# Constant matmuls on TensorE ahead of two groups of projections and behind early blocks of row maxima

## The chip, the cores and the metric

The kernel runs on one core of one Trainium2 chip. A core has TensorE (PE, matmuls, with its weight loads shown apart as PEld), VectorE (DVE), ScalarE (ACT), GpSimd (POOL) and SyncE (SP, which issues DMAs). Each engine works off its own list of instructions in order and waits on semaphores. TensorE writes to PSUM, eight banks of 128 x 512 floats, and the other engines read from there. The metric is the device time of one execution in microseconds (us). TensorE's clock has two levels here, 1.2 and 2.4 GHz; the profile calls them a granted clock of 0.50 and 1.00.

## The reference

Tokens: 2 sequences of 1024, 128 wide. A feed-forward part with a shared expert and 32 routed ones, attention with 16 heads of 8, and the feed-forward part again:

```python
x = x + 0.5 * ffn(layernorm(x))
x = x + attn(layernorm(x))
x = x + 0.5 * ffn(layernorm(x))

# attn: qkv = x @ W_qkv_v.T @ W_qkv_u.T ; heads of 8
scores = einsum('bhtd,bhsd->bhts', q, k) * scale
y = einsum('bhts,bhsd->bhtd', softmax(scores), v)
y = y @ W_o_v.T @ W_o_u.T

# ffn: shared swiglu + the one expert that argmax(x @ gate_w) names, its input scaled by sigmoid(max)
```

## The kernel before

Every engine has its own hand-written program, so what follows is an order in the code and no scheduler's choice. The tokens are 16 tiles of 128, or four quads of four tiles. The program is `ffn(0)`, `attention()`, `ffn(1)`. The change lies in TensorE's part of `attention()`, lines 1418 to 1580, which goes as follows.

- The rest of the first shared expert (`sh_late`, lines 1274 and 1285).
- First sequence, `sequence_rows(0)`: transposes of normalised rows (line 1202). They wait for `xn_ready` from VectorE (lines 825 to 846: sum, statistics, an inverse root in small steps, then three of four tiles' rows) and for `xn_act_ready` from ScalarE (line 631, the fourth tile's rows). ScalarE copies the result to `xnT`.
- `project_qk(0)` to `(3)` (line 1434: f32, 128x512 each, in banks 4 to 7) and `project_v(0)`, `(1)` (line 1440, banks 2 and 3).
- ScalarE, VectorE and GpSimd split q and k in three bf16 parts (`part0` line 731, `rest_sb` lines 1101 and 585, `part1` line 738, `part2` line 591). SyncE stores the parts to DRAM (lines 432 and 437) and, once the first sequence's are there, loads them back stacked as `q_stack` and `k_stack` (lines 450 and 452), twelve DMAs a stack.
- VectorE then normalises the second sequence; TensorE does `sequence_rows(1)` and `project_qk(4)` to `(7)`.
- Row maxima ahead of the main loop: 24 blocks (`MBLOCKS` 16 + `AHEAD` 8). `max_scores(j, part)`, line 1482, is two bf16 matmuls of 512 columns that use 48 of the array's 128 rows. They fill `pair[j % 2]` (two banks), which VectorE reads with one `TENSOR_REDUCE` (line 1118). Block j waits until block j - 2 has been read. Behind blocks 8 and 9 stand `project_v(2)` and `(3)`.
- The main loop over 16 units of 8 chunks: per half chunk one block of maxima, two matmuls of scores (line 1494, 51 rows) with exponentials on ScalarE (line 778), and the weighing of the values (line 1505, 128 rows, 32 columns of the array each). There are 256 blocks of maxima in all. A unit waits for its maxima, which reach the stacks over `m_parts`, `m_transpose` and a DMA.

In VectorE's program the 256 reductions stand in one row, with only a unit's closing normalisation between them.

Of the kernel before, what the change touches and what calls it, by code (L numbers as in the profile page):

```python
# [13 lines left out]
P = 128  # L14
# [127 lines left out]
def at_least(eng, sem, value):  # L142

    if not isinstance(value, int) or value > 0:
        eng.wait_ge(sem, value)


def build(nc, x_in, w_qkv_v, w_qkv_ut, w_o_v, w_o_ut, gate_w, sh_gate, sh_up, sh_down, r_gate, r_up, r_down, out):
# [9 lines left out]
    with ExitStack() as ctx:  # L158
        def sb(name, shape, dt=F32):
            return ctx.enter_context(nc.sbuf_tensor(name, shape, dt))  # L160

        def sem(name):
            return ctx.enter_context(nc.semaphore(name))
# [9 lines left out]
        bank = [pair[i // 2][:, i % 2 * BANK:(i % 2 + 1) * BANK] for i in range(4)]  # L173
# [18 lines left out]
        before = sb("before", [P, P], BF16)  # L192
        onesb = sb("onesb", [P, P], BF16)
# [124 lines left out]
        part0_sb = sem("part0_sb")  # L318
# [872 lines left out]
        def _(pe):  # L1191
# [106 lines left out]
            def ffn(n):  # L1298
# [114 lines left out]
                for j in range(TURNS - 4, TURNS):  # L1413
                    if j + 1 < TURNS:
                        h_transpose(j + 1, j + 1)
                    down(j, j, e[j - TURNS + 12])

            def attention():

                pe.wait_ge(y_done, TURNS)  # L1420
# [4 lines left out]
                def sequence_rows(b):  # L1425
                    for g in (2 * b, 2 * b + 1):
                        at_least(pe, xnT_ready, QUADS + g - 1)
                        transpose_rows(1, g, bank[g % 2])
# [8 lines left out]
                def project_v(i):  # L1437
                    for c in range(4):
                        t = 4 * i + c
                        ins = nc.tensor.matmul(v_bank(i)[:, c * P:(c + 1) * P], xnT[:, t * P:(t + 1) * P],  # L1440
                                               w_qkv[:, 2 * P:3 * P], start=True, stop=True)
                    ins.then_inc(v_ps, 1)

                pe.wait_ge(shh_sb, 2 * QUADS)
                sequence_rows(0)
                pe.wait_ge(weights_sb, 1)
# [2 lines left out]
                pe.wait_ge(shy_added, QUADS)  # L1449
                project_v(0)  # L1450
                project_v(1)
                sequence_rows(1)
                for i in range(4, 8):
                    project_qk(i)
# [18 lines left out]
                def max_scores(j, part):  # L1473

                    u, (h, t) = j // MBLOCKS, max_block(j % MBLOCKS)
                    g, half, a, l = GROUP_OF[u], HALF_OF[u], h // 2, h % 2
                    rows, r = slice(HALF * a, HALF * a + QK_ROWS), g % STACKS
                    if part == 0:
                        if j % MBLOCKS == 0 and half == 0:
                            pe.wait_ge(stack_loaded[r], 16 * 12 * (g // STACKS + 1))  # L1480
                        at_least(pe, smax_read, j - 1)
                    ins = nc.tensor.matmul(pair[j % 2][:, part * BANK:(part + 1) * BANK], q_stack[r][rows, half, l, t * P:(t + 1) * P],  # L1482
                                           k_stack[r][rows, l, part * BANK:(part + 1) * BANK], start=True, stop=True)
                    if part == 1:
                        ins.then_inc(smax_ps, 1)
# [78 lines left out]
                for j in range(MBLOCKS):  # L1564
                    for part in range(2):
                        max_scores(j, part)
                    if j in (8, 9):
                        pe.wait_ge(part0_sb, j - 1)
                        project_v(j - 6)
                pe.wait_ge(v_act_sb, 2)  # L1570
                for j in range(MBLOCKS, MBLOCKS + AHEAD):
                    for part in range(2):
                        max_scores(j, part)
                    if j == MBLOCKS + 2:
                        m_transpose(0)
                for u in range(UNITS):
# [4 lines left out]

            ffn(0)
            attention()
            ffn(1)

# [24 lines left out]
```

## Time and profile before

| what | us |
|---|---|
| median of 3 runs | 625.03 |
| lowest, highest | 625.02, 626.34 |
| span of the profiled execution, first to last instruction | 633.2 |
| TensorE busy in it | 549.9 (87%) |
| VectorE busy in it | 463.5 (73%) |
| ScalarE busy in it | 385.9 (61%) |
| mean granted clock of TensorE | 0.927 |

The profiled execution has no time of its own besides its span, which is 8.2 us above the median of the timed runs. Durations and starts below are in the frame of that execution, counted from its first instruction. The length that the timeline gives a matmul holds the way through the array; two matmuls behind each other start closer together than that, and the distance of their starts is what TensorE is held for.

### The profile page before, as it was taken

To read this page: it belongs to the slowest core of one execution; us is meant where nothing else is said; L and a number is where in the kernel's file an instruction comes from. 1 tells how busy PE (TensorE), PEld (TensorE's weight loads), DVE (VectorE), ACT (ScalarE), POOL (GpSimd) and SP (SyncE) were. 2 spreads that over 40 slices of the span, in tenths; PEclk is the share of its full clock that TensorE was granted. 3 is DMA by queue.
4 is the path that set the end of the run, shared out by engine and by line. 5 is a ranking of instruction groups with operands and counts; after the bars stand their busy time and mean duration, and the time that the engine had idled before them with its cause. 6 is when DMAs were issued, how large, how long until landed. Compare 5 with 4: busy or idle time off the path is not lost.

```text
span 633.2 us, 13827 instructions
## 1 busy us (share of the span) xinstructions
PE 549.9 (87%) x4594; PEld 218.0 (34%) x4594; DVE 463.5 (73%) x869; ACT 385.9 (61%) x831; POOL 148.1 (23%) x238
## 2 busy tenths in 40 slices
PE   3767999944789999999999999999999985799991
PEld 3435444422221222222222222222224444534541
DVE  5942444456578999999999999999996584534442
ACT  2501344313504999999999999999997742134440
POOL 2275344524500000000000000000000043215542
PEclk9986999987755999999999999999999997989996
DMA  8995222122331000101001010000000000111113
GB/s 270 352 363 162 76 86 86 47 73 101 121 127 50 2 3 1 52 3 50 4 5 49 2 53 3 2 2 3 2 2 2 3 26 27 33 39 55 52 39 143
DMA packets 39280, 40.70 MB, mean 64 GB/s; under 512 B 5193, under 2 KB 33502, under 8 KB 39216
## 3 DMA queue, kind: packets, MB, share of 16 engines
q1 hardware_dynamic: 36144, 35.58, 18.0%
q0 software_dynamic: 3072, 4.28, 2.0%
q8 instruction: 38, 0.62, 0.4%
q14 instruction: 26, 0.21, 0.1%
HBM read 26.85 MB, written 14.88 MB: 66 GB/s over the span
## 4 chain that ended last, share of the span: by engine, by line
PE 70%; DVE 12%; issue 5%; DMA 4%; ACT 4%; another core or an unknown queue 2%; POOL 1%; SPq 0%; POOLq 0%; ACTq 0%; DVEq 0%
PE bank L1505 22%; PE pair L1482 18%; PE pair L1366 8%; PE bank L1383 5%; DVE rowmax L1118 4%; PE pair L1375 3%; DMA xe<-rows 2%; ACT oT L791 2%; PE bank L1354 2%; PE bank L1494 1%; PE bank L1515 1%; PE bank L1274 1%; PE pair L1210 1%; PE bank L1434 1%
## 5 line engine op out<-in xcount | busy, mean ns | idle before, releaser
L1118 DVE TENSOR_REDUCE rowmax<-pair 128x1 f32<-128x1024 f32 x256 | 294.6, 1216 | 15.7 <-PE pair L1482 15.6
L778 ACT ACTIVATE arena<-bank 128x512 f32<-128x512 f32 x500 | 271.1, 597 | 30.8 <-PE bank L1494 23.6
L1482 PE MATMUL pair<-k_stack,q_stack 48*128 48x512 bf16 x512 | 162.7, 403 | 11.0 <-DVE rowmax L1118 9.9
L1505 PE MATMUL bank<-arena 128*32 128x256 f32 x2048 | 161.4, 393 | 3.1 <-ACT oT L791 0.7
L1494 PE MATMUL bank<-q_stack,k_stack 51*128 51x512 bf16 x500 | 152.2, 387 | 0.4 <-ACT arena L778 0.4
L1064 DVE TENSOR_TENSOR arena<-pair,arena 128x256 f32<-128x256 f32 x64 | 39.5, 617 | 73.5 <-ACT arena L685 59.2
L549 POOL DMA_INDIRECT y<-yb,slot_token x64 | 62.9, 983 | 88.3 <-ACT yb L690 69.6
L1505 PEld LDWEIGHTS bank<-arena 128*32 128x32 f32 x2048 | 43.4, 108 | 98.5 <-issue 63.5
L1366 PE MATMUL pair<-w_exp,xeT 128*64 x128 | 68.4, 617 | 0.8 <-ACT xeT L680 0.8
L1482 PEld LDWEIGHTS pair<-k_stack,q_stack 48*128 48x128 bf16 x512 | 28.4, 95 | 117.7 <-DVE rowmax L1118 83.7
L1368 PE MATMUL pair<-w_exp,xeT 128*64 128x512 f32 x128 | 68.4, 617 | 0.0
L540 POOL DMA_INDIRECT rows<-xn,slot_i x32 | 31.0, 969 | 77.9 <-DVE slot_i L982 69.1
L690 ACT ACTIVATE yb<-bank 128x128 f32<-128x128 f32 x64 | 17.7, 277 | 48.9 <-PE bank L1385 45.3
L685 ACT ACTIVATE arena<-pair 128x256 f32<-128x256 f32 x64 | 24.5, 383 | 31.4 <-PE pair L1368 31.3
L1383 PE MATMUL bank<-w_exp,arena 128*64 x256 | 41.7, 285 | 0.3 <-issue 0.3
L1385 PE MATMUL bank<-w_exp,arena 128*64 128x128 f32 x256 | 41.7, 285 | 0.0
L567 POOL COPY arena<-v_all 128x288 f32<-128x288 f32 x16 | 8.1, 509 | 128.8 <-PE bank L1505 128.8
L576 POOL TENSOR_TENSOR mpart<-zeros,rowmax 128x16 bf16<-128x16 f32 x16 | 3.5, 222 | 146.2 <-DVE rowmax L1118 146.2
L1494 PEld LDWEIGHTS bank<-q_stack,k_stack 51*128 51x128 bf16 x500 | 30.2, 94 | 11.7 <-ACT arena L778 5.5
L1202 PE MATMUL pair<-identf,xn 128*128 128x128 f32 x48 | 9.6, 351 | 27.3 <-DVE xn L846 20.7
L1375 PEld LDWEIGHTS pair<-identf,arena 128*128 128x128 f32 x128 | 12.9, 141 | 49.6 <-DVE arena L1064 33.5
L1383 PEld LDWEIGHTS bank<-w_exp,arena 128*64 128x64 f32 x256 | 26.2, 136 | 10.0 <-issue 6.3
(197 smaller groups left out, 594.0 us busy)
## 6 DMA issues: line engine op xcount, KB each, us to landing
xe<-rows SPq DMA_DIRECT2D x64, 66.0 KB
w_exp<-in_r_gate SPq DMA_DIRECT2D x4, 1024.0 KB
w_exp<-in_r_up SPq DMA_DIRECT2D x4, 1024.0 KB
w_exp<-in_r_down SPq DMA_DIRECT2D x4, 1024.0 KB
rows<-q_stack SPq DMA_DIRECT2D x1, 2112.0 KB, 8.6
rows<-empty_row SPq DMA_DIRECT2D x32, 66.0 KB
q_stack<-y SPq DMA_DIRECT2D x8, 256.0 KB, 3.7
q_parts<-arena SPq DMA_DIRECT2D x12, 128.0 KB, 2.1
```

What stands on the lines that cost most here:

```text
L549: nc.gpsimd.indirect_dma_start(y_dram[n], bass.IndirectOffsetOnAxis(slot_token[:, r:r + 1].bitcast(U32), 0), yb[r % 4][:, :], None, bounds ...
L778: nc.scalar.activation(prob[c % 2 * GH + head_of(u, c, k)], ring_bank("score", STEPS * u + i), ACT.Exp, scale=SCALE).then_inc(prob_ready, 1)
L1064: nc.vector.tensor_tensor(h_sb[r % 2].rearrange("p (c i) -> p i c", c=2), by_pair(bank[r % 2][:, INNER:2 * INNER]), by_pair(silu_sb[r % 2] ...
L1118: nc.vector.tensor_reduce(rowmax[u % 2][:, m:m + 1], pair[j % 2][:, :], AX_X, ALU.max).then_inc(smax_read, 1)
L1366: nc.tensor.matmul(bank[r % 2][0:PAGE, :], xeT[r % 2][:, 0:PAGE], w_exp[:, bass.ds(e, 2 * INNER)], start=True, stop=True)
L1368: nc.tensor.matmul(bank[r % 2][PAGE:P, :], xeT[r % 2][:, PAGE:P], w_exp[:, j * WROW:j * WROW + 2 * INNER], start=True, stop=True).then_inc ...
L1375: ins = nc.tensor.transpose(bank[2 + r % 2][:, c * P:(c + 1) * P], h_sb[r % 2][:, c * P:(c + 1) * P], identf[:, :])
L1383: nc.tensor.matmul(bank[(4, 7)[r % 2]][0:PAGE, 0:P], hT_sb[r % 2][:, c * P:c * P + PAGE], w_exp[:, bass.ds(e + at, P)], start=(c == 0), st ...
L1385: ins = nc.tensor.matmul(bank[(4, 7)[r % 2]][PAGE:P, 0:P], hT_sb[r % 2][:, c * P + PAGE:(c + 1) * P], w_exp[:, j * WROW + at:j * WROW + at ...
L1482: ins = nc.tensor.matmul(pair[j % 2][:, part * BANK:(part + 1) * BANK], q_stack[r][rows, half, l, t * P:(t + 1) * P], k_stack[r][rows, l, ...
L1494: nc.tensor.matmul(ring_bank("score", i), k_stack[r][rows, l, c * P:(c + 1) * P], q_stack[r][rows, half, l, :], start=True, stop=True).the ...
L1505: ins = nc.tensor.matmul(bank[6][32 * h:32 * (h + 1), cols], v_grp[u % 2][:, c, h, :], prob[c % 2 * GH + h][:, cols], start=(c == 0 and w ...
```

## The change

A helper `keep_busy(b, count)` issues `count` bf16 matmuls of the constants `onesb` (weights) and `before` (repeated four times, 512 columns), 128 rows high, into bank `b`. Nobody reads the result; the next real user of the bank overwrites it. It is called in three kinds of places:

- 24 into bank 2 ahead of the wait of `sequence_rows(0)`, and 40 into bank 0 ahead of `sequence_rows(1)`;
- one into bank 5 behind each of blocks 2 to 15, ahead of `project_v(2)` and `(3)` where these stand. Since bank 5 held `project_qk(5)`'s result, TensorE first waits at block 2 for `part0_sb` to reach 6;
- one into bank 5 behind each of blocks 16 to 23.

```diff
+            def keep_busy(b, count):
+
+                for _ in range(count):
+                    nc.tensor.matmul(b, onesb[:, :], before[:, :].unsqueeze(1).broadcast_to([P, 4, P]), start=True, stop=True)
+
             def attention():
...
+                keep_busy(bank[2], 24)
                 pe.wait_ge(shh_sb, 2 * QUADS)
                 sequence_rows(0)
...
                 project_v(0)
                 project_v(1)
+                keep_busy(bank[0], 40)
                 sequence_rows(1)
...
                 for j in range(MBLOCKS):
                     for part in range(2):
                         max_scores(j, part)
+                    if j == 2:
+                        pe.wait_ge(part0_sb, 6)
+                    if j >= 2:
+                        keep_busy(bank[5], 1)
                     if j in (8, 9):
                         pe.wait_ge(part0_sb, j - 1)
                         project_v(j - 6)
...
                 for j in range(MBLOCKS, MBLOCKS + AHEAD):
                     for part in range(2):
                         max_scores(j, part)
+                    keep_busy(bank[5], 1)
                     if j == MBLOCKS + 2:
                         m_transpose(0)
```

TensorE's list from the end of the shared expert (L1285) to the second sequence's projections. Here `pair<-before,onesb` is the helper's matmul, and L1202 are the transposes that wait for normalised rows:

```order
 L1285 MATMUL pair<-w_sh,arena 128x128 x8
+L1421 MATMUL pair<-before,onesb 128x512 x24
 L1202 MATMUL pair<-identf,xn 128x128 x8
-L1434 MATMUL bank<-xnT,w_qkv 128x512 x4
-L1440 MATMUL pair<-w_qkv,xnT 128x128 x8
+L1439 MATMUL bank<-xnT,w_qkv 128x512 x4
+L1445 MATMUL pair<-w_qkv,xnT 128x128 x8
+L1421 MATMUL pair<-before,onesb 128x512 x40
 L1202 MATMUL pair<-identf,xn 128x128 x8
```

Nothing changes its place; 24 matmuls stand ahead of the first wait for rows, and 40 ahead of the second. Lines from 1421 on are shifted by five.

TensorE's list of before from the second sequence's projections to the matmul that turns the first unit's maxima (L1521):

```order
L1434 MATMUL bank<-xnT,w_qkv 128x512 x4
L1482 MATMUL pair<-k_stack,q_stack 128x512 x18
L1440 MATMUL bank<-w_qkv,xnT 128x128 x4
L1482 MATMUL pair<-k_stack,q_stack 128x512 x2
L1440 MATMUL bank<-w_qkv,xnT 128x128 x4
L1482 MATMUL pair<-k_stack,q_stack 128x512 x18
L1521 MATMUL bank<-identb,mpart 128x128
```

The same stretch of the changed kernel, from the seventh block of maxima on (L1489 are the maxima, L1445 is `project_v`):

```order
L1489 MATMUL pair<-k_stack,q_stack 128x512 x2
L1421 MATMUL bank<-before,onesb 128x512
L1489 MATMUL pair<-k_stack,q_stack 128x512 x2
L1421 MATMUL bank<-before,onesb 128x512
L1445 MATMUL bank<-w_qkv,xnT 128x128 x4
L1489 MATMUL pair<-k_stack,q_stack 128x512 x2
L1421 MATMUL bank<-before,onesb 128x512
L1445 MATMUL bank<-w_qkv,xnT 128x128 x4
```

Every block of two matmuls now has a third one behind it, 22 in all, and the order of the others is kept. The lists of VectorE, ScalarE and SyncE are the same as before.

## Rows read from the trace of the kernel before

**Rows 1.** The page, 40 slices of the span: granted clock in tenths

```profile
PEclk9986999987755999999999999999999997989996
```

**Rows 2.** Windows: us, busy time (x count) of each engine, granted clock, DMA, GB/s

```profile
184.00:198.00 14.00, 12.22 (x25) 1.65 (x25) 13.94 (x13) 1.77 (x3) 1.09 (x5) 0.50 0.10 28
198.00:207.00 9.00, 8.43 (x49) 1.84 (x48) 7.39 (x7) 5.36 (x10) 0.00 (x0) 0.52 0.20 59
207.00:470.00 263.00, 256.70 (x2730) 71.68 (x2727) 259.75 (x249) 248.14 (x472) 21.69 (x84) 1.00 0.05 14
```

**Rows 3.** Windows of 2 us about the two waits and the first maxima

```profile
136.00:138.00 2.00, 0.00 (x0) 0.00 (x0) 1.86 (x15) 0.00 (x0) 0.00 (x0) 1.00 0.00 0
138.00:140.00 2.00, 0.00 (x0) 0.00 (x0) 1.66 (x12) 0.00 (x0) 0.00 (x0) 0.61 0.00 0
152.00:154.00 2.00, 0.00 (x0) 0.00 (x0) 1.97 (x4) 0.00 (x0) 2.00 (x3) 0.52 0.68 228
172.00:174.00 2.00, 1.37 (x3) 0.24 (x4) 2.00 (x3) 0.63 (x1) 2.00 (x3) 0.64 0.52 180
```

**Rows 4.** The chain that ended last: start, us, what (x merged)

```profile
150.43 1.66 DVE v_all L1108 x8
...
158.76 0.78 DVE xn L846 x3
```

**Rows 5.** TensorE's timeline: start, us, line, out<-in, form, count [idle before <-releaser]

```profile
129.30 1.88 PE L1274 MATMUL pair<-xnT,w_sh 128*128 128x512 f32 x4
132.59 2.05 PE L1285 MATMUL pair<-w_sh,arena 128*128 128x128 f32 x16 [1.41 <-DVE arena L887]
141.05 1.09 PE L1202 MATMUL pair<-identf,xn 128*128 128x128 f32 x4 [6.41 <-ACT xn L631]
142.38 1.09 PE L1202 MATMUL pair<-identf,xn 128*128 128x128 f32 x4 [0.23 <-issue]
...
147.69 1.95 PE L1440 MATMUL pair<-w_qkv,xnT 128*128 128x128 f32 x16
159.63 1.94 PE L1202 MATMUL pair<-identf,xn 128*128 128x128 f32 x8 [9.99 <-DVE xn L846]
...
167.17 0.61 PE L1482 MATMUL pair<-k_stack,q_stack 48*128 48x512 bf16 x4
...
170.23 0.60 PE L1482 MATMUL pair<-k_stack,q_stack 48*128 48x512 bf16 x2 [0.53 <-DVE rowmax L1118]
171.36 0.60 PE L1482 MATMUL pair<-k_stack,q_stack 48*128 48x512 bf16 x2 [0.53 <-DVE rowmax L1118]
...
194.90 2.19 PE L1482 MATMUL pair<-k_stack,q_stack 48*128 48x512 bf16 x4 [0.16 <-DVE rowmax L1118]
197.25 1.03 PE L1482 MATMUL pair<-k_stack,q_stack 48*128 48x512 bf16 x2 [0.15 <-DVE rowmax L1118]
```

**Rows 6.** One line's matmuls, 140 to 200 us: ns min/median/max, starts, form

```profile
L1482 PE MATMUL pair<-k_stack,q_stack x51: 376/606/631, 167.2 to 199.6; 48*128 48x512 bf16 x51
```

**Rows 7.** Groups by line, 126 to 160 us: xcount | busy us, mean ns | idle before

```profile
L1274 PE MATMUL pair<-xnT,w_sh 128*128 128x512 f32 x4 | 1.9, 593 | 0.0
```

**Rows 8.** VectorE's timeline of the row maxima, 166 to 215 us

```profile
167.81 10.45 DVE L1118 TENSOR_REDUCE rowmax<-pair 128x1 f32<-128x1024 f32 x9 [7.51 <-PE pair L1482]
180.00 1.22 DVE L1118 TENSOR_REDUCE rowmax<-pair 128x1 f32<-128x1024 f32 x1 [1.74 <-PE pair L1482]
182.97 21.29 DVE L1118 TENSOR_REDUCE rowmax<-pair 128x1 f32<-128x1024 f32 x18 [1.74 <-PE pair L1482]
205.86 1.23 DVE L1118 TENSOR_REDUCE rowmax<-pair 128x1 f32<-128x1024 f32 x1 [1.60 <-PE pair L1482]
207.41 8.01 DVE L1118 TENSOR_REDUCE rowmax<-pair 128x1 f32<-128x1024 f32 x7 [0.32 <-PE pair L1482]
```

**Rows 9.** SyncE's queue: the first stack's last load; then DMA issues of 160 to 200 us

```profile
163.66 0.29 SPq L452 DMA_DIRECT2D k_stack<-k_parts  x1
...
q_parts<-arena SPq DMA_DIRECT2D x6, 128.0 KB, 2.1
```

## The prediction

> **What bounds the kernel now.** I read the slices of the page first. The granted clock is below full in a few places, and one of them, slices 9 to 13 (some 127 to 206 us), is where the change works [rows 1]. The table of windows then says what bounds each stretch. From 207 to 470 us VectorE is busy 259.75 of 263 us, with its row maxima, at a full clock [rows 2]: the 256 reductions in a row are the bound, and whatever moves their start or takes a hole out of them should reach the end of the kernel nearly one for one. TensorE is busy 256.70 there and has no room to pull the loop in by itself. So the question is when the first reduction starts, and what holes the row has until 208.
>
> VectorE's timeline gives both [rows 8]. The first reduction starts at 167.81; there are holes of 1.74 and 1.74 us behind blocks 8 and 9, where TensorE does `project_v(2)` and `(3)`, and of 1.60 and 0.32 in the first unit of the loop. All four wait for maxima from TensorE. Between them the reductions follow at the pace of a block.
>
> The clock in that stretch: TensorE's two waits for rows are idle spells of 6.41 and 9.99 us [rows 5], and in each the clock goes from 1.00 to 0.50 (0.61 in 138 to 140, 0.52 in 152 to 154) [rows 3]. It came back while the projections ran, and fell once more at the first maxima (0.64 in 172 to 174) [rows 3], although TensorE never stood still there for longer than 0.53 us between blocks [rows 5]. It then stayed at 0.50 from 184 to 198 with TensorE busy 12.22 of 14 us [rows 2]. What ran there were matmuls of 48 rows. It came back only when the weighing with its 128 rows had begun, at the end of the window 198 to 207 [rows 2].
>
> **The change part by part.** Price of one constant matmul (512 columns, bf16), from maxima of the same columns: at full clock two take 0.60, one 0.376, so one more 0.60 - 0.376 = 0.22 us; at low clock 1.03 - 0.631 = 0.40 (the lengths of one are the least and the greatest of rows 6) [rows 5, 6]. An f32 matmul of 512 columns stands in the trace as two instructions, each of which is held for (1.88 - 0.59) / 3 = 0.43 at full clock [rows 5, 7], twice a bf16 one. By that a constant takes 0.21 and, at half the clock, 0.43. I take 0.22 and 0.43.
>
> First wait: TensorE is free at 132.59 + 2.05 = 134.64 and its clock is still 1.00 at 136 to 138 [rows 3, 5]. 24 x 0.22 = 5.3, so the constants end at 139.9, 1.1 us ahead of the rows at 141.05. They lie wholly in the idle spell and cost nothing. If the clock were low when they start, 24 x 0.43 = 10.3 would end at 145 and hold up the rows by 3.9; rows 3 exclude that for the first wait. What they buy: the second set of transposes still starts at 142.38, since it waits for VectorE's rows. From there to `project_v` at 147.69 TensorE now takes 5.31 us. At full clock this is 4 x 0.11 + 4 x 2 x 0.43 = 3.9 us (0.11 from the 16 short matmuls in 1.95 us) [rows 5]. Gain 1.4. The split of q and k hangs on it, and with it SyncE's stores and loads, and VectorE's copies at 150.43 [rows 4], behind which the second normalisation stands.
>
> Second wait: everything in it moves 1.4 earlier and keeps its length. 40 x 0.22 = 8.8 of an idle spell of 9.99 [rows 5]: free again, with 1.2 us left. From 159.63 to the first maxima at 167.17 TensorE takes 7.54 us now [rows 5]. At full clock: 0.8 until VectorE has the second quad's rows (three tiles in 0.78 [rows 4]), 0.4 of transposes and 4 x 2 x 0.43 = 3.44, 4.7 in all, so 2.8 less, and with the 1.4 TensorE would be ready 4.2 earlier, at 163.0.
>
> But the maxima need the first stack. Its last load is issued at 163.66 [rows 9]; a store of this queue landed 2.1 us after its issue [rows 9], so 165.8, and at the latest it was there at 167.17, when the maxima began without a wait. 1.4 earlier that is 164.4 to 165.8. The start of the reductions gains between 1.4 and 2.8; I take 2.4, near the short landing, since that last load moves only eight rows. Of the 4.2 us some 1.8 go into a new wait for the DMAs.
>
> New wait at block 2 for `part0_sb`: queued behind it on TensorE are all further blocks. ScalarE's copies of `project_qk(5)` move with the projections and end about 4 us ahead of their old time, ahead of block 2. Nothing.
>
> Blocks 2 to 23, 22 constants. At full clock a block is spaced 171.36 - 170.23 = 1.13 us, and two matmuls need 0.43, so 0.22 more is hidden; VectorE sets the pace [rows 5]. At low clock a block is spaced (197.25 - 194.90) / 2 = 1.18 [rows 5], and 2 x 0.43 + 0.43 = 1.28 (with 0.40 each, 1.20) is more than that: TensorE becomes the bound and each block costs 0.02 to 0.10 more. I take 0.10. So all depends on the clock, and here I go by rows 2 and 3: it fell with 48-row matmuls alone, and of three matmuls now one is full height. Moreover TensorE stands idle for some 1.8 us ahead of the maxima, and blocks 0 and 1 have no constant. I expect the clock to fall in the first blocks as before. It should come back at `project_v(2)`, where with the constants TensorE runs without a gap and mostly at full height; and as nothing changed in what follows, fall again before the main loop. Bounds: it never falls (below), or it never comes back (below).
>
> The sum of this case: start of the reductions -2.4; 16 blocks at low clock with a constant, +1.6; `project_v(2)` at low clock with its constant ahead of it, +0.4; the hole behind block 9 at partly full clock, -0.8 of 1.74; six blocks at full clock, 6 x 0.05 = -0.3; entry to the loop as before. Together -1.5: 631.7 of span against 633.2, and against the median of 625.03, **623.5**. I take differences of the profiled execution over to the median as they are.
>
> A rule of the Trainium skill speaks against my reading of the clock. The page "TensorE: Matmul & The Clock Gate", section "Why this matters for your kernels", says that TensorE holds its high clock as long as there are no long idle gaps between bursts. The trace disagrees in the first maxima, where gaps of 0.53 us went with the fall; the measurement decides. By that rule the constants in the two waits would be all that is needed, and the result is the rival H below.
>
> **The rivals.**
>
> H, the clock holds from the first wait to the main loop. For it: constants of full height in every block, and both idle spells filled. Against it: the short idle spell ahead of the maxima and the 48-row blocks that fell before. Sum: start -2.4, 18 blocks x 0.05 = -0.9, the two holes behind `project_v` -3.5 (at full clock a block, its constant and `project_v` are 0.43 + 0.22 + 0.9, which the reductions in hand cover), the holes at the loop's entry 1.60 + 0.32 = -1.9 [rows 8]. -8.7: 616.3.
>
> P, it falls in the first blocks, comes back at `project_v(2)` and then holds. -2.4 + 0.6 (six low blocks) + 0.4 - 0.8 - 0.65 (13 blocks) - 1.9 = -4.8: 620.3. Against it: the twelve blocks behind `project_v` are alike to those in which I expect the fall.
>
> S, the slower side: the clock falls in the waits in spite of the constants (the idle rest of 1.1 us and the wait between two sets of transposes do it), so the start gains nothing, and is low through all 24 blocks. Then each constant is on TensorE's bound: 22 x 0.10 = 2.2, and 2 x 0.4 behind blocks 8 and 9: +3.0, 628.0. The point from which it decides is the clock at the start of the maxima together with a lost first gain; with the first gain kept the same low clock gives 625.6, no change. The same engine at low clock could also meet the 40 constants: 40 x 0.43 = 17.2 against a spell of 9.99 would hold up the rows by 7. Rows 5 speak against it, since `project_v(1)` ran at full clock (16 in 1.95 us) just ahead.
>
> **How the numbers follow.** The main case 0.54, P 0.21, H 0.11, S 0.14. The point at which the clock changes is not the same in every run, and shifts each of these by a microsecond or so; the runs shown differ by 1.3. What a measurement can tell from no change is 0.2%, 1.25 us. The main case at -1.5 with its spread is half below that bound: 0.27 faster, 0.25 same, 0.02 slower. P and H are faster (0.32), S is 0.11 slower and 0.03 the same. So faster 0.59, same 0.28, slower 0.13. The range takes in H and the main case's upper end, and the milder part of S: 616.0 to 626.8.
>
> **What the changed profile would show.** First, constants at 134.6 to some 140 and 148 to 157, with the granted clock 1.00 to the start of the maxima; if it is 0.50 at the first projections, the -2.4 is wrong. Second, the first reduction at some 165.4, and ahead of it TensorE idle for DMAs; if it starts at 164 or less the stack's landing was priced too high. Third, the spacing of reductions: 1.28 where the clock is 0.50, 1.13 to 1.14 where it is 1.00; if the clock is 1.00 from the start of the maxima to 200, H was right. Fourth, the holes behind blocks 8 and 9: one of about 2.2 and one of about 1. Fifth, holes of together some 1.9 at the loop's entry, and a loop of the same length as before. The forecast fails if the clock holds in the blocks, or if the loop gives the gain back.

## The result and the profile after

The changed kernel takes 631.22 us (median of 5 runs, 628.73 to 631.80), the kernel before 625.98 on the same chip (median of 5, 625.02 to 628.03). The ratio is 1.0064, with a 95% interval of 1.0047 to 1.0082: the change makes the kernel slower by 0.64%, some 4 us. The forecast was 623.5 in a range of 616.0 to 626.8, and it was wrong in the sign.

The execution of the changed kernel that was profiled took 631.37 us, with a span of 629.6. By its span it would be shorter than the trace before the change (633.2), and this is a trap: that older trace is of an unusually long execution. The kernel before was profiled once more among the experiments (e1_before, 628.3 us, span 626.5), and its maxima start within 0.35 us of the old ones everywhere, the first at 167.53 and the last at 475.22, against 167.81 and 475.56. The other 6 us lie behind the maxima. e1_before's traced execution is in turn the slowest of its twelve runs (623.95 to 628.3), but in the stretches of the table below the two old traces agree to 0.12 us. The granted clock on the page of the later execution:

```profile
PEclk9986999997755999999999999999999999999996
```

and of the changed kernel:

```profile
PEclk9986999999775899999999999999999999899996
```

The 7 and the 8 in slices 34 and 36 of [rows 1] stand in neither; the changed kernel has one 8, in slice 35. So below, "before" is e1_before where traces are compared. Executions also differ by up to 2 us ahead of the place of the change, so starts are counted from VectorE's first normalised row of the first sequence (L846), which starts at 139.78 in e1_before and at 139.12 in the changed kernel.

The windows of the changed kernel (us, busy time of PE, PEld, DVE, ACT and POOL with counts, granted clock, DMA share, GB/s), which answer to [rows 2, 3]:

```profile
134.00:140.00 6.00, 5.28 (x25) 2.18 (x23) 5.49 (x34) 0.77 (x2) 0.00 (x0) 1.00 0.10 33
147.00:157.00 10.00, 9.13 (x45) 4.14 (x43) 9.06 (x43) 1.58 (x3) 4.55 (x5) 1.00 0.49 163
164.00:166.00 2.00, 0.84 (x4) 0.15 (x4) 0.56 (x1) 1.41 (x4) 1.84 (x3) 0.71 0.37 123
166.00:168.00 2.00, 1.28 (x3) 0.23 (x3) 2.00 (x3) 1.47 (x3) 2.00 (x2) 0.50 0.35 102
168.00:180.00 12.00, 12.00 (x30) 3.43 (x30) 8.36 (x7) 1.41 (x5) 2.30 (x3) 0.50 0.57 191
182.00:188.00 6.00, 5.24 (x20) 1.21 (x18) 5.28 (x5) 0.79 (x4) 0.00 (x0) 1.00 0.07 23
190.00:206.00 16.00, 15.54 (x51) 2.81 (x54) 13.64 (x12) 6.01 (x11) 0.85 (x4) 0.50 0.17 51
212.00:470.00 258.00, 252.16 (x2682) 70.47 (x2674) 255.15 (x245) 243.44 (x464) 21.23 (x83) 1.00 0.05 15
```

The two waits are filled and the clock stays at 1.00 through both. It falls at the first maxima, comes back for 182 to 188 and falls again. From 168 to 180 TensorE is busy all 12 us and VectorE only 8.36: the bound has changed over. TensorE's timeline (start, us, line, out<-in, form, count, idle before), which answers to [rows 5]:

```profile
133.93 5.34 PE L1421 MATMUL pair<-before,onesb 128*128 128x512 bf16 x24
140.23 0.63 PE L1202 MATMUL pair<-identf,xn 128*128 128x128 f32 x4 [0.95 <-ACT xn L631]
...
147.33 8.80 PE L1421 MATMUL pair<-before,onesb 128*128 128x512 bf16 x40
157.51 1.40 PE L1202 MATMUL pair<-identf,xn 128*128 128x128 f32 x8 [1.39 <-DVE xn L846]
158.83 3.70 PE L1439 MATMUL bank<-xnT,w_qkv 128*128 128x512 f32 x8
164.60 0.84 PE L1489 MATMUL pair<-k_stack,q_stack 48*128 48x512 bf16 x4 [2.07 <-DMA k_stack<-k_parts]
166.72 1.03 PE L1489 MATMUL pair<-k_stack,q_stack 48*128 48x512 bf16 x2 [1.28 <-DVE rowmax L1118]
167.68 0.61 PE L1421 MATMUL bank<-before,onesb 128*128 128x512 bf16 x1
168.22 1.03 PE L1489 MATMUL pair<-k_stack,q_stack 48*128 48x512 bf16 x2
169.19 0.61 PE L1421 MATMUL bank<-before,onesb 128*128 128x512 bf16 x1
169.73 1.03 PE L1489 MATMUL pair<-k_stack,q_stack 48*128 48x512 bf16 x2
```

Ahead of the first maxima TensorE now stands 2.07 us for the stack. With the first constant behind a block the waits are gone and a block takes 1.50 (166.72, 168.22, 169.73). VectorE's maxima, which answer to [rows 8]:

```profile
165.44 3.57 DVE L1118 TENSOR_REDUCE rowmax<-pair 128x1 f32<-128x1024 f32 x3 [7.26 <-PE pair L1489]
169.29 1.23 DVE L1118 TENSOR_REDUCE rowmax<-pair 128x1 f32<-128x1024 f32 x1 [0.28 <-PE pair L1489]
...
180.04 1.23 DVE L1118 TENSOR_REDUCE rowmax<-pair 128x1 f32<-128x1024 f32 x1 [1.99 <-PE pair L1489]
182.72 8.08 DVE L1118 TENSOR_REDUCE rowmax<-pair 128x1 f32<-128x1024 f32 x7 [1.46 <-PE pair L1489]
191.09 1.23 DVE L1118 TENSOR_REDUCE rowmax<-pair 128x1 f32<-128x1024 f32 x1 [0.28 <-PE pair L1489]
...
208.05 1.23 DVE L1118 TENSOR_REDUCE rowmax<-pair 128x1 f32<-128x1024 f32 x1 [1.60 <-PE pair L1489]
```

Each block at the low clock leaves VectorE a hole: thirteen times 0.28 in this trace, and once 0.39, a block's distance of 1.51 (once 1.61) in place of some 1.18.

### The profile page after: what moved, and what is told of

Same layout as the page of the kernel before. It is cut to its first block, busy times and chain, and to the rows that moved or that the text cites. A ratio compares the mean times of both kernels' runs of the same rounds, so it can differ in the third digit from the quotient of the medians.

```text
span 629.6 us, 13999 instructions
## 1 busy us (share of the span) xinstructions
PE 563.0 (89%) x4680; PEld 219.2 (35%) x4680; DVE 464.7 (74%) x869; ACT 386.0 (61%) x831; POOL 148.1 (24%) x238
## 3 DMA queue, kind: packets, MB, share of 16 engines
HBM read 26.85 MB, written 14.88 MB: 66 GB/s over the span
## 4 chain that ended last, share of the span: by engine, by line
PE 69%; DVE 9%; DMA 9%; issue 5%; ACT 3%; POOL 2%; SPq 2%; POOLq 0%; ACTq 0%; DVEq 0%
PE bank L1512 22%; PE pair L1489 21%; PE pair L1366 7%; DMA xe<-rows 4%; PE bank L1383 4%; PE pair L1375 2%; POOL rows L540 2%; DVE rowmax L1118 1%; PE bank L1354 1%; ACT oT L791 1%; PE bank L1421 1%; PE bank L1501 1%; PE bank L1522 1%; PE pair L1285 1%; DMA q_stack<-y 1%
## 5 line engine op out<-in xcount | busy, mean ns | idle before, releaser
L1489 PE MATMUL pair<-k_stack,q_stack 48*128 48x512 bf16 x512 | 162.6, 402 | 9.2 <-DVE rowmax L1118 6.5
L1489 PEld LDWEIGHTS pair<-k_stack,q_stack 48*128 48x128 bf16 x512 | 28.6, 95 | 108.6 <-DVE rowmax L1118 68.8
L1354 PE MATMUL bank<-identf,xe 128*128 128x128 f32 x64 | 19.7, 310 | 11.1 <-DMA xe<-rows 8.9
```

## Where the time went in every kernel

All kernels of this study, in the same four stretches read from VectorE's maxima. "Loads" is the issue of the first stack's first load (L450) and "first" the start of the first maximum, both counted from the first normalised row; then the distances of starts from the 1st to the 24th maximum, from there to the 31st (the loop's entry), and from the 31st to the 256th. "Store" is the length of the fifth of the six issues in the q stores' group (L437). All in us; ratios go against the kernel before on the same chip, with their 95% interval.

| kernel | loads | first | 1 to 24 | 24 to 31 | 31 to 256 | store | ratio |
|---|---|---|---|---|---|---|---|
| e1_before | 16.51 | 27.75 | 30.51 | 10.21 | 266.97 | 0.60 | 1.0004 [0.9989, 1.0019] |
| changed kernel | 15.78 | 26.32 | 34.80 | 10.62 | 266.97 | 1.11 | 1.0064 [1.0047, 1.0082] |
| e2_waits_only | 16.21 | 26.47 | 30.62 | 10.46 | 267.01 | 1.54 | 1.0005 [0.9992, 1.0019] |
| e3_blocks_only | 16.58 | 27.84 | 33.56 | 10.51 | 266.97 | 0.60 | 1.0081 [1.0058, 1.0104] |
| e5_rows48 | 16.32 | 27.19 | 31.55 | 10.06 | 266.97 | 1.65 | 1.0006 [0.9985, 1.0028] |
| e4_hold_all | 15.82 | 26.22 | 27.35 | 8.31 | 266.94 | 1.15 | 0.9922 [0.9900, 0.9945] |
| e6_hold_one | 16.19 | 26.51 | 32.55 | 11.26 | 266.94 | 1.53 | 1.0069 [1.0046, 1.0092] |
| e7_two_nobridge | 15.86 | 26.85 | 35.91 | 8.30 | 266.98 | 1.19 | two groups, below |
| e8_trim | 16.33 | 26.62 | 26.67 | 8.30 | 266.97 | 1.66 | 0.9912 [0.9886, 0.9939] |
| e9_first24 | 15.27 | 25.56 | 30.60 | 9.44 | 266.95 | 0.60 | 0.9961 [0.9945, 0.9976] |
| e10_f32 | 15.27 | 25.90 | 26.67 | 8.30 | 266.94 | 0.60 | 0.9902 [0.9879, 0.9926] |
| e11_waits_f32 | 15.27 | 25.83 | 30.60 | 9.46 | 266.94 | 0.60 | 0.9969 [0.9951, 0.9987] |

For the changed kernel the stretches give -1.43 + 4.29 + 0.41 = +3.3 us, of the +4.0 that the ratio is. Each row is one execution: those of e4 (618.43), e6 (627.44) and e8 (619.13) are the fastest of their kernel, and their stretches come out 1.4 to 2.5 us shorter in all than their ratios say. The loop's length is the same in all to 0.07, so what is won or lost ahead of it does reach its end.

## The experiments

**One part alone.** e1_before is the old kernel, e2 keeps the 64 constants of the waits, e3 keeps those behind blocks. As diffs against the changed kernel, e2 and then e3:

```diff
-                    if j == 2:
-                        pe.wait_ge(part0_sb, 6)
-                    if j >= 2:
-                        keep_busy(bank[5], 1)
...
-                    keep_busy(bank[5], 1)
```

```diff
-                keep_busy(bank[2], 24)
...
-                keep_busy(bank[0], 40)
```

> The kernel before, unchanged, timed against itself and profiled once more. Its earlier profiled execution had a span of 633.2 us, 8.2 above the median of the runs, while the changed kernel's had 629.6 beside a median of 631.2. Theory A (the change itself costs some 5 us, and the earlier profiled execution of the kernel before was a slow one outside the changed stretch): ratio 1.000, and a span near 624 to 626, with the stretch from the first row maximum's block 30 to the end some 6 us shorter than before and the first maxima where they were, 167 to 168. Rival B (the kernel before really has a span of 633 and the timed difference comes from outside): a span of 633 again.

> The 24 and 40 constants ahead of the two waits stay, the 22 behind the blocks of maxima go. Theory A (the waits' constants gain some 1.4 to 2.4 us at the first maximum, and the block constants lose it and more because TensorE becomes the bound at its low clock): first maximum some 2 us earlier than in the kernel before, blocks again 1.18 us apart at low clock, time 1.5 to 2.4 below the kernel before, ratio 0.996 to 0.998. Rival C (the waits' constants themselves cost time, for instance by what they do to the clock or the memory later on): ratio 1.002 or more.

> The 22 constants behind blocks 2 to 23 of maxima stay, those of the two waits go. Theory A: blocks 1.51 us apart at low clock against 1.18 in the kernel before, 16 to 20 of them at low clock, so 5 to 7 us more, less up to 1 where the clock comes back behind a projection of values; time 4 to 7 above the kernel before, ratio 1.006 to 1.011. Rival C: ratio within 0.2% of 1, with the loss of the change sitting in the waits.

Measured: 626.08, 626.00 and 630.37 us beside 626.14. So the loss is made behind blocks (+0.8%), as e3's expectation had it, and the constants in the waits bring nothing that can be told from zero, where 0.996 to 0.998 was expected, although their first maximum comes 1.28 earlier. That small gain has a reason in SyncE's queue. In e1_before:

```profile
148.39 3.83 SPq L437 DMA_DIRECT2D q_parts<-arena  x6
...
156.30 0.77 SPq L450 DMA_DIRECT2D q_stack<-q_parts  x1
```

and in e2_waits_only:

```profile
147.13 4.77 SPq L437 DMA_DIRECT2D q_parts<-arena  x6
...
155.97 0.77 SPq L450 DMA_DIRECT2D q_stack<-q_parts  x1
```

The stores start 1.25 earlier counted from the rows, and their six issues then take 0.94 longer, all of it in the fifth. At that moment the trace has a transfer that e1_before does not have there. The DMA queues of e2_waits_only from 149 to 151:

```profile
q8 instruction: 1, 0.02, 3.7%
```

This is a fetch of instructions (its one packet takes 1.19 us from 149.69, the fifth store's issue 1.54 from 149.72). On the same queue of e1_before the next one behind 127.5 us is at 177.4.

**The height of the constant.** e5_rows48 is the changed kernel with the constants behind blocks on 48 rows, as the maxima have them (from block 16 on in bank 6):

```diff
+            def keep_busy_rows(b):
+                rows = slice(0, QK_ROWS)
+                nc.tensor.matmul(b, onesb[rows, :], before[rows, :].unsqueeze(1).broadcast_to([QK_ROWS, 4, P]), start=True, stop=True)
...
-                        keep_busy(bank[5], 1)
+                        keep_busy_rows(bank[5])
...
-                    keep_busy(bank[5], 1)
+                    keep_busy_rows(bank[6])
```

> The changed kernel with its 22 block constants on rows 0 to 47 of the array in place of all 128 (those behind blocks 16 to 23 go to bank 6 for that); the constants of the two waits stay. Theory F (in the changed kernel a block at low clock took 1.51 us where three matmuls of 0.43 make 1.28, because a full-height matmul shares no time with its 48-row neighbours and its weights load only when they are through, 0.11 on either side): blocks at low clock 1.18 to 1.30 apart, first to last block some 4 us shorter than in the changed kernel, time near the kernel before, ratio 1.000 to 1.003. Rival G (the third matmul and its write to PSUM cost it whatever its height): blocks 1.5 apart, ratio 1.006 to 1.009. Under either the clock should fall in the blocks and not come back behind them before the main loop.

Measured: 626.52 beside 626.16. VectorE's maxima at the low clock:

```profile
181.22 10.69 DVE L1118 TENSOR_REDUCE rowmax<-pair 128x1 f32<-128x1024 f32 x9 [1.74 <-PE pair L1494]
192.29 10.63 DVE L1118 TENSOR_REDUCE rowmax<-pair 128x1 f32<-128x1024 f32 x9 [0.39 <-PE pair L1494]
```

Nine in 10.69, 1.19 each, at a granted clock of 0.50: just as without a constant, where it was 21.29 for eighteen [rows 8]. With 128 rows the block took 1.51, 0.32 more. Two things lie in this difference. Three matmuls of 0.43 behind each other are 1.28, more than 1.19, so some must run side by side, and TensorE's timeline shows it:

```profile
184.84 1.03 PE L1494 MATMUL pair<-k_stack,q_stack 48*128 48x512 bf16 x2 [0.19 <-DVE rowmax L1118]
185.67 0.63 PE L1426 MATMUL bank<-before,onesb 48*128 48x512 bf16 x1
185.98 0.61 PE L1494 MATMUL pair<-k_stack,q_stack 48*128 48x512 bf16 x1
186.10 0.63 PE L1426 MATMUL bank<-before,onesb 48*128 48x512 bf16 x1
186.38 0.63 PE L1494 MATMUL pair<-k_stack,q_stack 48*128 48x512 bf16 x1
```

The blocks of maxima alternate between rows 0 to 47 and 64 to 111 of the array (`max_block` and the slice in `max_scores`), and the 48-row constant stands on rows 0 to 47. It starts 0.12 behind a maximum of the other half (186.10, 185.98) and runs beside it; one on all 128 rows leaves no half free, so TensorE needs 1.28 at the least, 0.09 above 1.19. The other 0.23 is what a block with a full-height constant takes beyond 1.28, and that doesn't hang on this comparison: in the same trace a 48-row constant starts 0.43 behind a maximum on its own rows (185.67, the second of that pair having started at 185.25), while in the changed kernel the 128-row one starts 0.56 behind the second of its pair.

**More of it.** e4_hold_all tries to keep the clock: nine constants behind `project_qk(7)` as a bridge to the first maxima, two behind each block from block 0 on, and one in each of the first four half chunks of the loop.

```diff
                 sequence_rows(1)
...
+                keep_busy(bank[0], 9)
...
+                            if u == 0 and c < 2:
+                                keep_busy(bank[6], 1)
...
-                    if j == 2:
+                    if j == 0:
+                        keep_busy(bank[2], 2)
+                    if j == 1:
                         pe.wait_ge(part0_sb, 6)
-                    if j >= 2:
-                        keep_busy(bank[5], 1)
+                    if j >= 1:
+                        keep_busy(bank[5], 2)
...
-                    keep_busy(bank[5], 1)
+                    keep_busy(bank[5], 2)
```

> The changed kernel with more constants: nine behind the last projection of q and k (the wait for the first stack), two behind each of the 24 blocks (0 and 1 included), and one behind each half chunk of the first unit's chunks 0 and 1. Theory A (the loss is the low clock, at which a constant makes TensorE the bound; at full clock two maxima, two constants and the switches need about 1.1 us and hide under the 1.13 of a reduction): the granted clock stays 1.00 from the first wait into the main loop, the holes behind blocks 8 and 9 and at the entry of the loop shrink from some 5.4 us to under 1, and the time is 6 to 9 below the kernel before, ratio 0.986 to 0.991. Rival D (blocks at 48 rows bring the clock down whatever stands between): clock 0.50 in the blocks, each then some 1.9 us, time 10 to 15 above, ratio 1.016 to 1.024. Rival E (constants cost more than they give even at full clock, because of the switch between 48 and 128 rows): clock 1.00, blocks 1.2 to 1.3 apart, ratio 0.992 to 1.0.

Measured: 620.90 (618.43 to 621.80) beside 626.14. Its window over all blocks, and its TensorE at the first of them:

```profile
164.00:206.00 42.00, 41.37 (x245) 11.03 (x244) 40.04 (x36) 18.98 (x41) 7.53 (x15) 1.00 0.29 92
```

```profile
161.55 2.10 PE L1421 MATMUL pair<-before,onesb 128*128 128x512 bf16 x9
163.91 0.59 PE L1490 MATMUL pair<-k_stack,q_stack 48*128 48x512 bf16 x2 [0.25 <-DMA k_stack<-k_parts]
164.43 0.61 PE L1421 MATMUL pair<-before,onesb 128*128 128x512 bf16 x2
164.97 0.60 PE L1490 MATMUL pair<-k_stack,q_stack 48*128 48x512 bf16 x2
```

The clock is 1.00 all through, a pair of maxima, two constants and the two changes between them take 1.06, and VectorE's pace of 1.13 hides them. The ratio is just short of what was expected (0.986 to 0.991). The holes behind `project_v` and at the entry shrink to 0.40, 0.74 and 0.29, 1.4 in all where under 1 was expected, and the 1st to the 24th maximum take 27.35 us where they took 30.51; the entry is 1.90 shorter.

**Which part of that holds the clock.** e6_hold_one has the bridge and one constant per block, e7_two_nobridge two per block and no bridge, e8_trim is e4 without those behind blocks 8 and 9. The edits are to e4_hold_all:

```diff
@@ e6_hold_one: likewise for blocks 0 and 16 to 23 @@
-                        keep_busy(bank[5], 2)
+                        keep_busy(bank[5], 1)
@@ e7_two_nobridge @@
-                keep_busy(bank[0], 9)
@@ e8_trim @@
-                    if j >= 1:
+                    if j >= 1 and j not in (8, 9):
```

> e4_hold_all with one constant behind each block in place of two; the nine ahead of the maxima and those of the first unit stay. Theory A in the strict form (one full-height constant a block is too little, the second one is what held the clock): the clock falls within the first blocks, blocks at low clock 1.51 apart, time 3 to 6 above the kernel before, ratio 1.003 to 1.009. Rival H2 (the idle spell ahead of the maxima was what brought the clock down in the changed kernel): clock 1.00 throughout, time like e4_hold_all, ratio 0.990 to 0.994.

> e4_hold_all without the nine constants ahead of the maxima, so that TensorE stands idle some 2 us for the first stack; two constants behind each block stay. Theory A in the strict form: the clock holds or falls only by the idle spell; if it falls, a block with two constants takes 1.9 to 2.0 us at low clock until the clock is back, so 2 to 6 us more than e4_hold_all. Rival H2 (the idle spell is what counts): the clock falls at the start of the maxima in most runs, ratio 0.997 to 1.003. If it holds all the same, ratio 0.991 to 0.994.

> e4_hold_all without the two constants behind blocks 8 and 9, where the projection of values follows. In e4_hold_all those two blocks' followers came 1.62 and 1.96 us after them in place of 1.13. Expected: both spaced 1.13 to 1.35, so 0.8 to 1.3 us less than e4_hold_all, with the clock still 1.00; ratio 0.989 to 0.992. Rival: the clock falls behind them, and the time rises by 2 or more.

e6 measured 629.56 beside 626.16. Its TensorE where the clock falls:

```profile
171.10 0.60 PE L1490 MATMUL pair<-k_stack,q_stack 48*128 48x512 bf16 x2 [0.21 <-DVE rowmax L1118]
171.64 0.39 PE L1421 MATMUL bank<-before,onesb 128*128 128x512 bf16 x1
172.24 1.03 PE L1490 MATMUL pair<-k_stack,q_stack 48*128 48x512 bf16 x2 [0.21 <-DVE rowmax L1118]
173.20 0.61 PE L1421 MATMUL bank<-before,onesb 128*128 128x512 bf16 x1
173.74 1.03 PE L1490 MATMUL pair<-k_stack,q_stack 48*128 48x512 bf16 x2
```

The bridge carries the full clock into the blocks, and one constant per block loses it, with no gap above 0.54 us since the bridge. e7's ten runs fell into two groups, four of 618.79 to 620.73 and six of 627.94 to 632.06, with mean granted clocks of 0.978 to 0.981 and of 0.959 to 0.968. The profiled one, 629.19, is of the upper group, and there is no trace of the lower:

```profile
163.00:184.00 21.00, 20.40 (x48) 4.58 (x49) 11.27 (x10) 4.21 (x10) 5.80 (x6) 0.51 0.46 148
```

TensorE had waited 2.40 us for the stack, the clock fell at 163.5, and a block with two constants then took 1.93. All eighteen runs of the kernels with the bridge and two constants a block (e4, e8, e10) lie at 618.43 to 622.89, with mean clocks of 0.974 to 0.984. So the bridge decides whether the clock is there at the first maxima, and without it the kernel falls to either side from run to run. e8 measured 620.36 beside 626.16, no different from e4 within the intervals; its 1st to 24th maximum take 0.68 less, where 0.8 to 1.3 was expected: the followers of blocks 8 and 9 came 1.27 and 1.62 behind them, the second later than the 1.35 of the expectation. In its 42 us of blocks the clock is 1.00.

**The late store.** e9_first24 keeps only the 24 constants of the first wait. e10_f32 is e8_trim, and e11_waits_f32 is e2_waits_only, with the waits' constants as float32 products: the same time with half as many instructions.

```diff
+            def keep_busy_f32(b, count):
+                for _ in range(count):
+                    nc.tensor.matmul(b, identf[:, :], identf[:, :].unsqueeze(1).broadcast_to([P, 4, P]), start=True, stop=True)
...
-                keep_busy(bank[2], 24)
+                keep_busy_f32(bank[2], 6)
...
-                keep_busy(bank[0], 40)
+                keep_busy_f32(bank[0], 10)
```

> Only the 24 constant matmuls of the first wait are left, not the 40 ahead of the second half's projections and none behind blocks. Theory (the late fifth q store comes from an instruction fetch that the 64 constants together pull to 148 to 150 us, and nearly the whole gain ahead of the loop is made by the first wait's constants, as the first stack ends the wait behind the second half's projections): the fifth q store's issue takes 0.60 us as in e1_before, the first row maximum starts about 1.3 us earlier, counted from the normalised rows, than in e1_before, the blocks stand 1.18 apart at the low clock, the loop behind is as before, and the whole time is the same to 0.3% (ratio 0.997 to 1.001). Rival: the second half's projections, at the low clock in part, end after the first stack has landed, and then the first maximum is no more than 0.5 us earlier; or the fifth store is still above 1 us, and then the number of constants isn't what makes it late.

> e8_trim with the constants of the two waits as 6 and 10 products of float32 operands, which take about as long in all with half as many instructions. Theory (the instructions of the 64 constants pull a fetch to the fifth q store): the fifth store's issue falls from 1.66 in e8_trim to 0.60 us, the first row maximum comes 0.5 to 1.0 us earlier than in e8_trim, counted from the normalised rows, the clock stays at 1.00 through the blocks, and the ratio to the kernel before is 0.988 to 0.991 (e8_trim 0.991). Rival: the store stays above 1 us, since what makes it late is not the number of instructions, and the time is e8_trim's; or float32 products don't hold the clock, and then it falls at the first blocks and the ratio is above 1.00.

> e2_waits_only with its 64 constants as 6 and 10 products of float32 operands: the same time on TensorE in half as many instructions, nothing behind blocks. Theory (what the constants of the second wait cost is the late fifth store, through the instructions that they add; the clock ahead of the first maximum is worth next to nothing, since the first stack ends that wait): the fifth q store's issue takes 0.60 us, the first stack's loads begin 15.3 us behind the first normalised row as in e9_first24 (16.2 in e2_waits_only), the first maximum starts 25.5 to 26.0 behind that row (26.5 in e2_waits_only), and the ratio is 0.996 to 0.998, near e9_first24 (0.9961) and below e2_waits_only (1.0005). Rival: constants in the second wait cost their gain in another way, whatever their instructions; then the ratio is 1.000 or above with a store of 0.60.

Measured: e9 623.91 beside 626.24, e10 620.20 beside 626.24, e11 624.27 beside 625.81. In all three the stores take what they took before the change, here in e11_waits_f32:

```profile
146.68 3.83 SPq L437 DMA_DIRECT2D q_parts<-arena  x6
150.56 1.18 SPq L432 DMA_DIRECT2D k_parts<-arena  x2
154.58 0.77 SPq L450 DMA_DIRECT2D q_stack<-q_parts  x1
```

The fetch went to 164.4, 161.1 and 165.4 us, and the first load is issued 15.27 us behind the rows in all three. In every other kernel with the 64 constants it is late by what the fifth store is longer than 0.60: 16.21 - 15.27 = 0.94 in e2, where 1.54 - 0.60 = 0.94; 0.51 and 0.51 in the changed kernel; 0.55 and 0.55 in e4; 1.06 and 1.06 in e8. A fetch delays another issue as well where it meets one: in e10 it meets a load of the first stack, which takes 0.92 where the same one takes 0.29 in the changed kernel.

e9's ratio is below what I had written (0.997 to 1.001), since the first maximum came 2.19 us earlier and not 1.3. The second half's projections were expected to end late at the low clock. They did not: the clock was back at 160.1, and TensorE still waited 0.28 for the stack:

```profile
156.68 1.94 PE L1202 MATMUL pair<-identf,xn 128*128 128x128 f32 x8 [10.00 <-DVE xn L846]
158.46 4.51 PE L1439 MATMUL bank<-xnT,w_qkv 128*128 128x512 f32 x8
163.24 0.61 PE L1488 MATMUL pair<-k_stack,q_stack 48*128 48x512 bf16 x4 [0.28 <-DMA k_stack<-k_parts]
```

So without the bridge and the constants behind blocks the 40 bring nothing: e9 and e11 are alike (0.9961 and 0.9969; e11 is within all that was expected of it), and with the 40 as bf16 the gain of the 24 is gone. The late store is only a part of that. From e11 to e2 the traces lose 0.94 at the first load, of which 0.64 arrive at the first maximum, and 1.00 more at the loop's entry, where no store is involved. e10 keeps the whole gain at the first load, but its time is not measurably below e8's: 0.72 earlier at the first maximum is 0.12% of the time, and the intervals are 0.24% to either side. The 0.72 is in the traces and within the 0.5 to 1 us that I had written; the timed runs can't tell it.

## Why the prediction was wrong

**Right.** The constants lie in the idle spells, 133.93 to 139.27 (forecast 134.6 to 139.9) and 147.33 to 156.13, with 0.95 and 1.39 us to spare, and hold the clock to the end of the projections. From the second set of transposes to `project_v` it is 145.55 - 141.56 = 3.99 us (forecast 3.9). TensorE then waits 2.07 for the stack (forecast 1.8). The clock falls at the first blocks (164.8), returns and falls once more, but it returns at 181.9, at the end of `project_v(3)`, and not at `project_v(2)` (177.12). The new wait at block 2 makes no hole. The hole behind block 8 is 1.99 (forecast 2.2). At the full clock VectorE sets the pace (seven in 8.08). The loop keeps its length.

**The step that failed: the price of a constant at the low clock.** The prediction worked out "2 x 0.43 + 0.43 = 1.28" for a block and took 0.10 more than before for it. It measured 1.51, +0.33. Most of the error is here: the 1st to the 24th maximum take 4.29 us more, where the terms of the sum for that stretch (+1.6 + 0.4 - 0.8 - 0.3) came to +0.9. The fourteen blocks at the low clock (thirteen in that stretch, one behind it) take 4.8 us more than the same ones in e1_before, against the +1.6, and this 3.2 is the largest part of the 4.8 between the forecast of -1.5 and the +3.3 of the stretches. The 0.43 per matmul was right. The mechanism, TensorE as the bound at the low clock, was right. What was left out is that going from matmuls of 48 rows to one of 128 and back isn't free. In the timeline the constant starts 0.96 behind its pair, 0.10 more than 2 x 0.43, and the next pair 0.54 behind the constant, 0.11 more than 0.43. e7 gives the same with two: 4 x 0.43 + 2 x 0.11 = 1.94, measured 1.93. At the full clock a pair, a constant and both switches take 0.85 (e6, 164.67 to 165.52), again 3 x 0.21 + 0.22, so that a switch costs some 0.11 at either clock. The price doesn't show there, since 0.85 is below VectorE's 1.13. e5 agrees, with constants that make no change of height the block is back at 1.19 and the kernel at no change, but it doesn't isolate the 0.23, since its constants also run beside maxima of the other half of the array. The bounds that I gave (0.40 and 0.43 for a constant) were the durations of matmuls of one height among their like; the nearest row to an alternation was not one of them.

**A term half lost: the start of the maxima.** Forecast -2.4, measured -1.43. Of the sequence (-1.4 from the first projections, about 1 from the second) the fifth store took back 0.51. Without that delay the same step gives -1.92 in e11 and -2.19 in e9, within the bounds of 1.4 to 2.8. The prediction counted the constants' time, but not their number. The forecast also gave the whole second part to the 40 constants; e9 gets as much without them, since the stack ends that wait in either case.

**A second term:** the hole behind block 9 is 1.46, not 0.94, because the clock returned only at 181.9 (in e6, where it was back at 178.9, the 11th maximum starts 2.23 behind the 10th in place of 2.68). And the entry took 0.41 longer, which the forecast had as unchanged. Of it 0.28 is the same price once more: the 25th maximum starts 1.51 behind the 24th in the changed kernel and in e3, and 1.23 in e1_before and in e2. The other 0.13 stands at the second hole (the 29th to the 30th), as do e2's 0.25, and no run settles those.

**The rival H** was the gain that was there to be had, with twice the constants and a bridge. Of its 8.7 us e4 has -1.53 - 3.16 - 1.90 = -6.6 by the stretches and 4.9 by the ratio. Its reason had come from a rule of the Trainium skill, the page "TensorE: Matmul & The Clock Gate", section "Why this matters for your kernels", by which the high clock lasts as long as no long idle gap stands between bursts. The traces do not agree: in e6 the clock fell behind gaps of at most 0.54 us, and in the changed kernel it stayed at 0.50 while TensorE was busy 12.00 of 12 us. The remark of the prediction that the two starting conditions, the idle spell ahead of the maxima and blocks 0 and 1 without a constant, would lose it, is half shown. e7 (the idle spell) lost it in six runs of ten. e6 has one constant behind blocks 0 and 1 too and lost it all the same, at 172.1, so that their lack is not what decides, but that one per block is too few there. That the same low clock makes each constant a cost was the mechanism of rival S, whose price (0.10) was too low in the same way. The prediction put the case of a first gain kept and a low clock through the blocks at 625.6; that is what happened, but for the stretch of 182 to 188, and it cost 4 us instead.

**What stays open.** e9 and e11 also pass the loop's entry 0.8 us faster than e1_before, and e2 doesn't; the clock came back there at 201.1 and 202.4, in e2 at 205.8. An earlier start of the weighing may carry it over; no run isolates this. And it may not be in every run: the mean granted clocks of e9's twelve runs form two groups, 0.948 in five (622.52 to 622.82 us) and 0.942 to 0.945 in seven (623.62 to 626.18), and the traced one is of the first. What in the matmuls holds the clock is open too. No run has two 48-row constants behind each block, so height and number are not told apart there. What the traces show is that the clock came back behind the projections of values wherever one full-height constant stood behind each block (changed kernel, e3 and e6, for 6.8 to 6.9 us), and stayed at 0.50 there in e5, e2, e9, e11 and the kernel before. That the fetched instructions are TensorE's is inferred: between e2 and e11 only its list differs, and the profile doesn't name the engine. e5 differs in its bank from block 16 on, besides the rows; its blocks in bank 5 (the first nine maxima in 10.62, 165.45 on) and in bank 6 show the same pace, so the bank is not the cause.

## What to carry to other kernels

Price a filler by what stands on either side of it: an alternation of 48-row and 128-row matmuls has cost 0.22 us per round here, and a filler that is free at the full clock can be what bounds the stretch at the low one, so put in enough to hold the clock (bridge the idle spell, two per 1.13 us block: ratio 0.991) or none. Count the instructions that a filler adds, not only its time, and use the form with the fewest per microsecond: 64 more of them moved a fetch onto a store of the critical path, whose issue became 0.5 to 1.1 us longer, and 0.64 us of it reached the first maximum in e2. And where a trace's span is far from the timed median, take a second trace before its far end is believed; two spans here said 3.6 us faster for a kernel that is 4 us slower.

## What the runs showed of the hardware

- An instruction fetch lengthens the DMA issue it falls together with: 0.60 us became 1.11 to 1.66, and 0.29 became 0.92. SyncE waits for a semaphore only ahead of the first of the six stores, and the delay passes one for one to the first load behind them (to the first maximum 0.64 of 0.94 and 0.72 of 1.06).
- A change of the matmuls' height between 48 and 128 rows costs 0.10 to 0.11 us, at 1.2 GHz and at 2.4 GHz alike (e7: a round of four matmuls in 1.93, 1.71 without; e6: of three in 0.85, 0.64 without).
- Matmuls of 48 rows on different halves of the array run side by side: in e5 a constant on rows 0 to 47 starts at 186.10, 0.12 behind a maximum on rows 64 to 111 that lasts to 186.59.
- A busy TensorE is no reason for a high clock: 1.2 GHz with 12.00 of 12 us busy in pairs of 48 rows with one full-height constant, 2.4 GHz in e4 with 41.37 of 42 us busy and two constants. Float32 products hold it through the two waits as bf16 ones do (e10: 1.00 in 134 to 140 and 147 to 156; behind its blocks stand bf16 ones).
